# Layer-norm boundaries of a four-block graph network: graph 0's normed rows handed on tile by tile, and graph 1's first statistics moved behind graph 0's first parts

## The chip, the cores and the metric

The kernel runs on all 8 cores of one Trainium2 chip, each core with its own two graphs. The time is device microseconds of the slowest core, a median over runs.

## The reference, cut to what matters

There are 16 graphs of 512 nodes with 128 features, and one 512x512 adjacency matrix. Four blocks follow one another, each with a layer norm and a ReLU ahead and a residual addition behind:

```python
h = jnp.maximum(_layernorm(x, axis=-1), 0.0)
x = x + _L0_gnn_ref(h, adj, ...)   # batch norms over all 16 graphs
h = jnp.maximum(_layernorm(x, axis=-1), 0.0)
x = x + _L1_gnn_ref(h, adj, ...)   # two graph convolutions, then LSTM windows
h = jnp.maximum(_layernorm(x, axis=-1), 0.0)
x = x + _L2_gnn_ref(h, adj, ...)   # h + two graph convolutions, halved
h = jnp.maximum(_layernorm(x, axis=-1), 0.0)
x = x + _L3_gnn_ref(h, adj, adj, ...)  # Chebyshev-like step, masked attention, feed-forward
```

Each of blocks 1, 2 and 3 begins by multiplying the normed rows by the adjacency over the nodes (`einsum('ts,bsh->bth', adj, ...)`). The three places where a residual is added, normed and handed to that product are called boundary 1, 2 and 3 here.

## The kernel before

A core owns graphs 0 and 1 (index `k`). A graph's 512 nodes are NT = 4 tiles of 128 rows, one tile to 128 partitions; HALF = 2 tiles are a half. The five engines run lists of instructions in the order of the code, with semaphores between them; nothing is reordered.

At a boundary the work of a half is as follows.

- VectorE adds the residual (`x_added`, L1166 to L1182, L1173 at boundary 3), takes the statistics of two tiles (`half_stats`, L360), combines them (`half_moments`, L367) and writes variance and negated mean (L371, L372). The combining waits for the statistics by the semaphore `ln_stats`.
- GpSimd raises to the power -1/2 (L380) and multiplies to a bias (L385).
- ScalarE norms and applies the ReLU, one tile to an instruction (`act_norm_half`, L416), into `hn`. The second tile of the half raises `own_norm` by 1.
- VectorE waits for `own_norm`, copies the half into `hnH` with a rounded type (L1188), waits for that copy by `own_hi`, and subtracts to get the low part `hnL` (L1190). This is `half_split`. It raises `own_lo` by 1.
- TensorE runs `over_nodes_split`: for each of the four tiles m three products of 512 columns, low by high matrix (L434), high by low matrix (L435), high by high matrix (L436). It waits for `own_lo` at tiles 0 and 2, where `pe` is given.

`halves_normed` (L1192) writes VectorE's order out by hand, after `x_added(layer, 0, 0)`: statistics and moments of graph 0's first half; addition, statistics, moments of graph 0's second half; addition and statistics of graph 1's first half; split of graph 0's first half; moments of graph 1's first half; split of graph 0's second half; addition, statistics and moments of graph 1's second half; the two splits of graph 1.

What stands around it differs from one boundary to the next. At boundary 1 (LN_L1) TensorE has blocks of a matrix squaring (`pe_block`, L499 and L502) before the first product, between the products of the two graphs, and later. At boundary 2 (LN_L2) the last squaring's blocks end before the first product, and behind graph 0's product come the transposes of its normed rows (L450) and a product for the eigenvector (L1676). At boundary 3 (LN_L3) the transposes of graph k's four normed tiles stand between tiles 1 and 2 of its product (`between`), and behind graph 0's product come `self_product(0)` (L1716, then L442), which waits for ScalarE's copy of the transposed rows (`rows_T_kept`, L796), and `neighbour_product(0)` (L442), and only then graph 1's product. ScalarE's order at boundary 3 is: the norms of graph 0, the first half of graph 1, `rows_T_kept(0)`, `neighbours_kept(0)` (L800), the second half of graph 1, `self_kept(0)` (L804).

Of the kernel before, what the change touches and what calls it, by code (L numbers as in the profile page):

```python
# [9 lines left out]
F32 = mybir.dt.float32  # L10
F32R = mybir.dt.float32r
ALU = mybir.AluOpType
ACT = mybir.ActivationFunctionType
# [4 lines left out]
OWN = GRAPHS // CORES  # L18
NT = NODES // P
# [29 lines left out]
HALF = NT // 2  # L49
# [63 lines left out]
def build(nc, d, out):  # L113
    with ExitStack() as ctx:
        v, a, g, t = nc.vector, nc.scalar, nc.gpsimd, nc.tensor
# [25 lines left out]
        X = sb("X", [P, OWN, NT, D])  # L141
# [196 lines left out]
        def ln_of(table, j, i=None):  # L338
            at = LN_AT[j]
            return table[:, at:at + LN_TILES[j]] if i is None else table[:, at + i:at + i + 1]  # L340
# [15 lines left out]
        def half_stats(dve, j, k, half):  # L356

            dve.wait_ge(x_ok, (j - LN_L1) + 1)
            for i in range(HALF):
                last = v.bn_stats(ST[:, LN_AT[j] + i, :], X[:, k, HALF * half + i, :])  # L360
            last.then_inc(ln_stats, 1)
# [49 lines left out]
        def act_norm_half(act, j, k, half):  # L411

            act.wait_ge(ln_bias, j + 1)
            for i in range(HALF):
                at = HALF * half + i
                last = a.activation(hn[:, k, at, :], X[:, k, at, :], ACT.Relu, bias=ln_of(NBIAS, j, i), scale=ln_of(RSTD, j, i))  # L416
            last.then_inc(own_norm, 1)

        def kept(b):

# [2 lines left out]
        def over_nodes_split(ps, high, low, start=True, stop=True, pe=None, parts=0, low_ok=own_lo, between=None):  # L423

            for m in range(NT):
                if between and m == HALF:
                    between()
                if pe and m % 2 == 0:

                    pe.wait_ge(low_ok, parts + m // 2 + 1)  # L430
                if low_ok is lo_ok:

                    pe.wait_ge(mat_lo_pool if m < 2 else mat_lo_dve, m % 2 + 1)
                t.matmul(ps, low[:, m, :], matH[:, m, :], start=start and m == 0, stop=False)  # L434
                t.matmul(ps, high[:, m, :], matL[:, m, :], start=False, stop=False)  # L435
                last = t.matmul(ps, high[:, m, :], matH[:, m, :], start=False, stop=stop and m == NT - 1)  # L436
            return last
# [132 lines left out]
        with nc.Block() as block:  # L570
# [300 lines left out]
            def _(pool):  # L871
# [66 lines left out]
                for i in range(TILES - 1):  # L938

                    k, j = i // NT, i % NT  # L940
                    pool_rstd(pool, LN_X2 + i)
                    pool.wait_ge(ln_bias, LN_X2 + i + 1)
                    g.tensor_scalar(Z1[:, k, j, :], Z[:, k, j, :], ln_of(RSTD, LN_X2 + i), ln_of(NBIAS, LN_X2 + i), ALU.mult, ALU.add).then_inc(q_aff, 1)
                    pool.wait_ge(q_aff, i + 1)
                    g.tensor_tensor(Z1[:, k, j, :], Z1[:, k, j, :], row("L3_g2"), ALU.mult).then_inc(q_mul, 1)
                    pool.wait_ge(q_mul, i + 1)
                    g.tensor_tensor(x1[:, k, j, :], Z1[:, k, j, :], row("L3_be2"), ALU.add).then_inc(q_x2, 1)
                    if i < TILES - 2:
                        x2_shifted(i)
                    if i < OWN:  # L950
                        pool.wait_ge(own_norm, 2 * (2 * OWN + i + 1))
                        g.tensor_tensor(X[:, i], X[:, i], row4("L3_be3"), ALU.add).then_inc(xb_ok, 1)

                pool_power(pool, LN_X2 + TILES - 1)
# [7 lines left out]
            def _(dve):  # L962
# [203 lines left out]
                def x_added(layer, k, half):  # L1166

                    rows = slice(HALF * half, HALF * (half + 1))
                    if layer == 2:

                        dve.wait_ge(rows_T, 2 * OWN + 1 + k + 1)
                        dve.wait_ge(f_half, k + 1)
                        v.scalar_tensor_tensor(X[:, k, rows], bank_tiles(3 * k + 2)[:, rows, :], 0.5, X[:, k, rows], ALU.mult, ALU.add).then_inc(x_ok, 1)  # L1173
                        return
                    source = bank_tiles(3 * k)
                    if layer == 0 and k == 0:

                        dve.wait_ge(rows_T, half + 1)
                        source = bank_tiles(YT_BANK[half])
                    else:  # L1180
                        dve.wait_ge(rows_T, OWN + 1 if layer == 0 else OWN + 1 + k + 1)
                    v.tensor_tensor(X[:, k, rows], X[:, k, rows], source[:, rows, :], ALU.add).then_inc(x_ok, 1)  # L1182

                def half_split(layer, k, half):

                    rows = slice(HALF * half, HALF * (half + 1))
                    dve.wait_ge(own_norm, 2 * (OWN * layer + k) + half + 1)
                    v.tensor_copy(hnH[:, k, rows], hn[:, k, rows]).then_inc(own_hi, 1)  # L1188
                    dve.wait_ge(own_hi, 2 * (OWN * layer + k) + half + 1)
                    v.tensor_tensor(hnL[:, k, rows], hn[:, k, rows], hnH[:, k, rows].bitcast(F32), ALU.subtract).then_inc(own_lo, 1)  # L1190

                def halves_normed(layer, ln):  # L1192

                    half_stats(dve, ln, 0, 0)
                    half_moments(dve, ln)
                    x_added(layer, 0, 1)
                    half_stats(dve, ln + 1, 0, 1)
                    half_moments(dve, ln + 1)
                    x_added(layer, 1, 0)
                    half_stats(dve, ln + 2, 1, 0)  # L1200
                    half_split(layer, 0, 0)
                    half_moments(dve, ln + 2)
                    half_split(layer, 0, 1)
                    x_added(layer, 1, 1)
                    half_stats(dve, ln + 3, 1, 1)
                    half_moments(dve, ln + 3)
                    half_split(layer, 1, 0)
                    half_split(layer, 1, 1)
# [261 lines left out]
            def _(pe):  # L1470
# [167 lines left out]
                def layer2():  # L1638
                    pe_blocks(pe, (E_LN2[0] + 2, E_LN2[0] + NT))

                    def hn_T(k):
                        pe.wait_ge(x_ok, 2 * (OWN + k + 1))
                        pe.wait_ge(own_norm, 2 * (OWN + k + 1))
                        transposes(bank_tiles(3 * k), [hn[:, k, i, :] for i in range(NT)]).then_inc(f_hT, 1)

                    over_nodes_split(bank(1), hnH[:, 0], hnL[:, 0], pe=pe, parts=2 * OWN).then_inc(own_agg, 1)
                    hn_T(0)
                    vector(0)
                    over_nodes_split(bank(4), hnH[:, 1], hnL[:, 1], pe=pe, parts=2 * (OWN + 1)).then_inc(own_agg, 1)
                    hn_T(1)  # L1650
                    vector(1)
                    for k in range(OWN):
                        pe.wait_ge(f_hF, k + 1)
                        t.matmul(bank(3 * k + 2), w("L2_w1_loop"), hF[:, k, :], start=True, stop=False)
                        pe.wait_ge(own_kept, OWN + k + 1)
                        t.matmul(bank(3 * k + 2), w("L2_w1_neigh"), aggS[:, k, :], start=False, stop=True).then_inc(f_c1, 1)
                    for k in range(OWN):
                        pe.wait_ge(f_h1, k + 1)
                        to_node_major(bank_tiles(3 * k), h1F[:, k, :], w("L2_w2_neigh")).then_inc(f_z, 1)
                    for k in range(OWN):  # L1660
                        t.matmul(bank(3 * k + 1), w("L2_w2_loop"), h1F[:, k, :], start=True, stop=False)
                    pe.wait_ge(nd_ok, 1)
                    t.matmul(bank(EIG[0])[:, 0:1], ones[:], num, start=True, stop=True).then_inc(nd_ps, 1)
                    for k in range(OWN):
                        pe.wait_ge(f_zl, k + 1)
                        over_nodes_split(bank(3 * k + 1), zH[:, k], zL[:, k], start=False).then_inc(f_c2, 1)
                    for k in range(OWN):
                        pe.wait_ge(f_o, k + 1)
                        transposes(bank_tiles(3 * k + 2), [oF[:, k, i * P:(i + 1) * P] for i in range(NT)]).then_inc(rows_T, 1)
                    keep_warm(bank(EIG[1]), 10)  # L1670
# [33 lines left out]
                        projected(1, part)  # L1704

                def rows_transposed(k):
                    pe.wait_ge(own_norm, 2 * (2 * OWN + k + 1))
                    transposes(bank_tiles(2 + k), [hn[:, k, i, :] for i in range(NT)]).then_inc(f_hT, 1)

                def neighbours(k, between=None):  # L1710
# [223 lines left out]
```

## Time and profile before

| | us |
|---|---|
| median of 3 runs | 310.93 |
| lowest, highest | 310.76, 350.9 |
| the profiled execution's own time | 310.93 |
| its span, slowest core (core 3) | 309.1 |
| spans of the 8 cores | 307.9 to 309.1 |
| TensorE busy | 294.0 (95%) |
| VectorE busy | 211.6 (68%) |
| ScalarE busy | 200.5 (65%) |
| GpSimd busy | 91.0 (29%) |

The span runs from the first to the last instruction of the core; the execution's own time has 1.8 us more around it. Matmuls are pipelined, so their recorded durations overlap: a product of 512 columns is recorded with 0.39 us, and in an undisturbed series the next one starts 0.23 us after it. In all rows times are microseconds from the span's start; PE is TensorE, PEld its weight loads, DVE VectorE, ACT ScalarE, POOL GpSimd.

### The profile page before, as it was taken

What the parts mean: (1) busy time and instruction counts of PE and PEld (TensorE: products, weight loads), DVE (VectorE), ACT (ScalarE), POOL (GpSimd) and SP (SyncE); (2) the same over time, 40 slices, a digit from 0 to 9 for tenths busy, and PEclk for the clock granted to TensorE, in tenths of its full rate; (3) what the DMA queues carried; (4) which work ended last, traced back from release to release, by engine and by line L of the source; (5) the groups of instructions that cost most, each with busy time, mean ns of one, the idle gap of its engine ahead of it and who ended that gap; (6) DMA issues with size and microseconds to landing.
All of it is one profiled execution on the core that took longest, in us unless ns stands there. A gap on an engine that the chain in (4) does not pass through costs nothing.

```text
span 309.1 us, 4984 instructions; the slowest of 8 cores (307.9 to 309.1 us)
## 1 busy us (share of the span) xinstructions
PE 294.0 (95%) x1651; PEld 216.7 (70%) x1651; DVE 211.6 (68%) x751; ACT 200.5 (65%) x428; POOL 91.0 (29%) x149
## 2 busy tenths in 40 slices
PE   8899999999998999999999999989979998999991
PEld 8886666666664444778568999966768866777781
DVE  0889976986576876761044566796557888899866
ACT  1667776579347887655385666776234289999850
POOL 0558987563100000220000011040022320285561
PEclk9999999999999999999999999999999999999998
DMA  7799900000000000000000000000000048400001
GB/s 191 192 304 293 359 19 1 1 0 2 0 0 0 0 2 2 0 0 2 0 0 0 0 2 1 2 1 0 2 1 0 2 106 199 105 2 2 1 3 68
DMA packets 4393, 14.43 MB, mean 47 GB/s; under 512 B 656, under 2 KB 1168, under 8 KB 3984
## 3 DMA queue, kind: packets, MB, share of 16 engines
q1 hardware_dynamic: 4368, 14.12, 16.2%
q8 instruction: 13, 0.21, 0.3%
q14 instruction: 12, 0.10, 0.1%
HBM read 10.45 MB, written 0.52 MB: 35 GB/s over the span
## 4 chain that ended last, share of the span: by engine, by line
PE 73%; ACT 10%; DVE 10%; DMA 3%; issue 1%; POOL 1%; POOLq 0%; DVEq 0%; ACTq 0%
PE PS L1544 9%; PE PS L1529 9%; PE PS L1604 9%; PE PS L434 8%; PE PS L436 8%; PE PS L435 8%; ACT SM L822 5%; PE PS L1615 4%; ACT PT L834 4%; PE PS L450 3%; PE PS L499 3%; PE PS L442 3%; DMA front<-in_front 3%; DVE ST L360 1%; PE PS L1729 1%
## 5 line engine op out<-in xcount | busy, mean ns | idle before, releaser
L380 POOL TENSOR_TENSOR AFFINE<-VE,MHALF 128x2 f32<-128x2 f32 (+3 forms) x36 | 32.1, 892 | 91.5 <-DVE NMEAN L372 46.3
L434 PE MATMUL PS<-mats,hnL 128*128 128x512 f32 x88 | 41.2, 468 | 2.8 <-DVE hnL L1190 2.6
L436 PE MATMUL PS<-mats,hnH 128*128 128x512 f32 x88 | 34.6, 393 | 0.0
L435 PE MATMUL PS<-mats,hnH 128*128 128x512 f32 x88 | 34.4, 391 | 0.0
L406 ACT ACTIVATE hn<-XR,AFFINE 128x128 f32<-128x128 f32 x56 | 23.1, 484 | 14.9 <-POOL AFFINE L393 14.8
L724 ACT ACTIVATE GA<-PS,GB 128x128 f32<-128x128 f32 (+3 forms) x72 | 25.6, 425 | 7.4 <-PE PS L1615 4.0
L1529 PE MATMUL PS<-aggS,W 128*128 128x512 f32 x64 | 30.0, 593 | 0.0
L499 PE MATMUL PS<-powers 128*128 128x512 f32 x96 | 28.2, 425 | 0.7 <-ACT powers L529 0.7
L1544 PE MATMUL PS<-hr,W 128*128 128x512 f32 x64 | 27.7, 593 | 0.2 <-ACT hr L682 0.2
L682 ACT ACTIVATE hr<-H,AFF 128x512 f32<-128x512 f32 x32 | 24.2, 805 | 3.1 <-PE PS L1544 2.6
L672 ACT ACTIVATE H<-PS,front 128x512 f32<-128x512 f32 x32 | 20.0, 675 | 8.3 <-PE PS L1529 8.3
L434 PEld LDWEIGHTS PS<-mats,hnL 128*128 128x128 f32 x88 | 16.6, 188 | 10.6 <-DVE hnL L1190 3.9
L1355 DVE CUSTOM_DVE_ANT_0 SM<-PS,adjN,NS 128x512 f32<-128x512 f32 x32 | 22.6, 746 | 1.7 <-PE PS L450 1.0
L1544 PEld LDWEIGHTS PS<-hr,W 128*128 128x128 f32 x64 | 12.1, 190 | 15.2 <-issue 12.6
L822 ACT ACTIVATE SM<-SM,MN 128x512 f32<-128x512 f32 x32 | 22.7, 715 | 0.0
L499 PEld LDWEIGHTS PS<-powers 128*128 128x128 f32 x96 | 17.1, 189 | 5.6 <-issue 1.4
L1084 DVE BATCH_NORM_STATS2 bst<-H 128x6 f32<-128x512 f32 x32 | 20.4, 679 | 0.5 <-ACT H L672 0.4
L435 PEld LDWEIGHTS PS<-mats,hnH 128*128 128x128 f32 x88 | 16.6, 188 | 5.9 <-issue 3.2
L878 POOL TENSOR_TENSOR hnL<-hn,hnH 128x512 fp32r<-128x512 f32 x13 | 16.8, 1292 | 11.2 <-DVE hnH L990 11.2
L436 PEld LDWEIGHTS PS<-mats,hnH 128*128 128x128 f32 x88 | 16.5, 188 | 3.9
L1053 DVE TENSOR_TENSOR aggS<-PS,dinvB 128x512 f32<-128x512 f32 x16 | 10.9, 683 | 11.7 <-PE PS L436 11.1
L450 PE MATMUL PS<-front,SM 128*128 128x128 f32 x128 | 16.9, 275 | 1.9 <-ACT PT L834 1.9
(274 smaller groups left out, 628.6 us busy)
## 6 DMA issues: line engine op xcount, KB each, us to landing
XR<-in_x SPq DMA_DIRECT2D x7, 512.0 KB, 12.5
W<-in_blocks SPq DMA_DIRECT2D x1, 3008.0 KB, 26.1
powers<-qk SPq DMA_DIRECT2D x12, 128.0 KB, 2.4
mats<-qk SPq DMA_DIRECT2D x12, 128.0 KB, 2.4
front<-in_front SPq DMA_DIRECT2D x1, 1112.5 KB, 7.8
adjN<-in_adjN SPq DMA_DIRECT2D x1, 1024.0 KB, 10.8
ROW<-in_rows SPq DMA_DIRECT2D x1, 704.0 KB, 18.2
X<-in_x SPq DMA_DIRECT2D x1, 512.0 KB, 8.6
```

The source lines that it names most:

```text
L380: g.tensor_tensor(ln_of(RSTD, j), ln_of(VE, j), MHALF[:, 0:LN_TILES[j]], ALU.pow).then_inc(ln_rstd, 1)
L434: t.matmul(ps, low[:, m, :], matH[:, m, :], start=start and m == 0, stop=False)
L435: t.matmul(ps, high[:, m, :], matL[:, m, :], start=False, stop=False)
L436: last = t.matmul(ps, high[:, m, :], matH[:, m, :], start=False, stop=stop and m == NT - 1)
L450: last = t.transpose(ps[:, i, :], x, ident)
L499: last = t.matmul(bank(EIG[n % 2]), eig_src(s)[:, m, r * P:(r + 1) * P], eig_src(s)[:, m, :], start=m == 0, stop=m == NT - 1 and s >= DOUB ...
L682: a.activation(hr[:, i % 2, h, :], H1[:, h, b, :], ACT.Relu, bias=AFF[:, 2 + h:3 + h], scale=AFF[:, h:h + 1]).then_inc(hr_ok, 1)
L724: a.activation(GA[:, k, gate, 0:width], gate_bank(k, n, gate), ACT.Tanh if gate == 2 else ACT.Sigmoid, bias=GB[:, 4 * (p - 1) + gate:4 * ( ...
L822: a.activation(SM[:, q % 3, h, :], SM[:, q % 3, h, :], ACT.Exp, bias=MN[:, q % 3, h:h + 1], scale=-1.0, accum_out=SUM[:, q // 2, n % HEADS ...
L1529: last = t.matmul(bank(2 + 2 * (b % 2) + h), w("L0_W1", h), aggS[:, b % 2, :], start=True, stop=True)
L1544: last = t.matmul(to, w("L0_W2", h), hr[:, i % 2, h, :], start=h == 0, stop=h == 1)
L1604: last = t.matmul(gate_bank(k, n, gate), w("L1_Wih", 4 * (p - 1) + gate), src, start=s == 0 or j == 0, stop=s == 0)
```

## The change

ScalarE raises `own_norm` at every tile (so 4 to a graph instead of 2, and the other waits on it are renumbered with `NT`). `half_split` works in steps of one tile for graph 0 (`k == 0`) and in steps of a half for graph 1; `own_hi` and `own_lo` are raised by the number of tiles. TensorE waits for `own_lo` at each tile. In `halves_normed` the split of graph 0's first half is moved ahead of the statistics of graph 1's first half. All of it holds at the three boundaries.

```diff
             for i in range(HALF):
                 at = HALF * half + i
-                last = a.activation(hn[:, k, at, :], X[:, k, at, :], ACT.Relu, ...)
-            last.then_inc(own_norm, 1)
+                a.activation(hn[:, k, at, :], X[:, k, at, :], ACT.Relu, ...).then_inc(own_norm, 1)
...
-                if pe and m % 2 == 0:
+                if pe and low_ok is own_lo:
+
+                    pe.wait_ge(own_lo, 2 * parts + m + 1)
+                elif pe and m % 2 == 0:
 
                     pe.wait_ge(low_ok, parts + m // 2 + 1)
...
                 def half_split(layer, k, half):
 
-                    rows = slice(HALF * half, HALF * (half + 1))
-                    dve.wait_ge(own_norm, 2 * (OWN * layer + k) + half + 1)
-                    v.tensor_copy(hnH[:, k, rows], hn[:, k, rows]).then_inc(own_hi, 1)
-                    dve.wait_ge(own_hi, 2 * (OWN * layer + k) + half + 1)
-                    v.tensor_tensor(hnL[:, k, rows], hn[:, k, rows], hnH[:, k, rows].bitcast(F32), ALU.subtract).then_inc(own_lo, 1)
+                    width = 1 if k == 0 else HALF
+                    for first in range(HALF * half, HALF * (half + 1), width):
+                        rows = slice(first, first + width)
+                        done = NT * (OWN * layer + k) + first + width
+                        dve.wait_ge(own_norm, done)
+                        v.tensor_copy(hnH[:, k, rows], hn[:, k, rows]).then_inc(own_hi, width)
+                        dve.wait_ge(own_hi, done)
+                        v.tensor_tensor(hnL[:, k, rows], hn[:, k, rows], hnH[:, k, rows].bitcast(F32), ALU.subtract).then_inc(own_lo, width)
...
                     x_added(layer, 1, 0)
+                    half_split(layer, 0, 0)
                     half_stats(dve, ln + 2, 1, 0)
-                    half_split(layer, 0, 0)
                     half_moments(dve, ln + 2)
                     half_split(layer, 0, 1)
```

## Rows read from the trace of the kernel before

**Rows 1.** The page: busy time by engine, the granted clock in 40 slices.
```profile
PE 294.0 (95%) x1651; PEld 216.7 (70%) x1651; DVE 211.6 (68%) x751; ACT 200.5 (65%) x428; POOL 91.0 (29%) x149
...
PEclk9999999999999999999999999999999999999998
```

**Rows 2.** Chain that ended last, boundary 1: start, us, what.
```profile
132.33 0.50 PE PS L434
```

**Rows 3.** Timeline, boundary 1: start, us, engine, instruction, idle before and releaser.
```profile
130.47 0.88 ACT L416 ACTIVATE hn<-X,AFFINE 128x128 f32<-128x128 f32 x2 [0.23 <-POOL AFFINE L385]
...
130.69 0.42 DVE L1182 TENSOR_TENSOR X<-X,PS 128x256 f32<-128x256 f32 x1
...
131.14 0.49 DVE L360 BATCH_NORM_STATS2 ST<-X 128x6 f32<-128x128 f32 x2
...
131.54 0.28 DVE L1188 CAST hnH<-hn 128x256 fp32r<-128x256 f32 x1
...
131.83 0.22 PE L502 MATMUL PS<-eyes 128*128 128x128 f32 x1
131.85 0.43 DVE L1190 TENSOR_TENSOR hnL<-hn,hnH 128x256 fp32r<-128x256 f32 x1
...
132.20 0.24 DVE L367 BATCH_NORM_AGGREGATE MV<-ST 128x2 f32<-128x6 f32 x2
...
132.55 0.16 DVE L372 TENSOR_SCALAR NMEAN<-MV 128x2 f32<-128x2 f32 x1
...
133.51 0.42 DVE L1182 TENSOR_TENSOR X<-X,PS 128x256 f32<-128x256 f32 x1
```

**Rows 4.** Timeline, boundary 1, graph 1's second half.
```profile
136.09 0.88 ACT L416 ACTIVATE hn<-X,AFFINE 128x128 f32<-128x128 f32 x2 [1.41 <-POOL AFFINE L385]
...
137.33 0.42 DVE L1190 TENSOR_TENSOR hnL<-hn,hnH 128x256 fp32r<-128x256 f32 x1
...
137.81 0.19 PEld L434 LDWEIGHTS PS<-mats,hnL 128*128 128x128 f32 x1 [0.45 <-DVE hnL L1190]
```

**Rows 5.** Timeline, boundary 2: the first product, and graph 1's tile 2.
```profile
205.35 0.50 PE L434 MATMUL PS<-mats,hnL 128*128 128x512 f32 x1 [0.97 <-DVE hnL L1190]
...
205.69 0.40 PE L435 MATMUL PS<-mats,hnH 128*128 128x512 f32 x1
...
210.34 0.43 DVE L1190 TENSOR_TENSOR hnL<-hn,hnH 128x256 fp32r<-128x256 f32 x1
...
210.82 0.19 PEld L434 LDWEIGHTS PS<-mats,hnL 128*128 128x128 f32 x1
...
211.23 0.39 PE L435 MATMUL PS<-mats,hnH 128*128 128x512 f32 x1
```

**Rows 6.** Timeline, boundary 3.
```profile
231.73 0.50 PE L434 MATMUL PS<-mats,hnL 128*128 128x512 f32 x1 [1.31 <-DVE hnL L1190]
...
233.19 0.88 ACT L416 ACTIVATE hn<-X,AFFINE 128x128 f32<-128x128 f32 x2 [1.01 <-POOL AFFINE L385]
...
233.98 0.58 ACT L796 ACTIVATE aggS<-PS 128x512 f32<-128x512 f32 x1
...
235.15 0.50 PE L1716 MATMUL PS<-bias_rows,minus_rows 2*128 2x512 f32 x1
...
236.98 0.43 DVE L1190 TENSOR_TENSOR hnL<-hn,hnH 128x256 fp32r<-128x256 f32 x1
...
239.21 0.48 PE L434 MATMUL PS<-mats,hnL 128*128 128x512 f32 x1
```

**Rows 7.** Groups by line and shape, VectorE: busy us, mean ns.
```profile
L982 DVE TENSOR_TENSOR mats<-front,mats 128x128 fp32r<-128x128 f32 x4 | 0.9, 286 | 0.0
...
L978 DVE CAST mats<-front 128x128 fp32r<-128x128 f32 x4 | 0.6, 219 | 0.0
```

**Rows 8.** Timeline, end of the LSTM: a 128-wide VectorE operation and the next.
```profile
200.48 0.29 DVE L1231 TENSOR_TENSOR CC<-IG,FC 128x128 f32<-128x128 f32 x1
...
200.69 0.41 DVE L1182 TENSOR_TENSOR X<-X,PS 128x256 f32<-128x256 f32 x1
```

More of the change, by code:

```diff
@@ L415, in act_norm_half @@
                 at = HALF * half + i
-                last = a.activation(hn[:, k, at, :], X[:, k, at, :], ACT.Relu, bias=ln_of(NBIAS, j, i), scale=ln_of(RSTD, j, i))
-            last.then_inc(own_norm, 1)
+                a.activation(hn[:, k, at, :], X[:, k, at, :], ACT.Relu, bias=ln_of(NBIAS, j, i), scale=ln_of(RSTD, j, i)).then_inc(own_norm, 1)
         def kept(b):
@@ L950, in _ @@
                     if i < OWN:
-                        pool.wait_ge(own_norm, 2 * (2 * OWN + i + 1))
+                        pool.wait_ge(own_norm, NT * (2 * OWN + i + 1))
                         g.tensor_tensor(X[:, i], X[:, i], row4("L3_be3"), ALU.add).then_inc(xb_ok, 1)
@@ L1642, in hn_T @@
                         pe.wait_ge(x_ok, 2 * (OWN + k + 1))
-                        pe.wait_ge(own_norm, 2 * (OWN + k + 1))
+                        pe.wait_ge(own_norm, NT * (OWN + k + 1))
                         transposes(bank_tiles(3 * k), [hn[:, k, i, :] for i in range(NT)]).then_inc(f_hT, 1)
@@ L1706, in rows_transposed @@
                 def rows_transposed(k):
-                    pe.wait_ge(own_norm, 2 * (2 * OWN + k + 1))
+                    pe.wait_ge(own_norm, NT * (2 * OWN + k + 1))
                     transposes(bank_tiles(2 + k), [hn[:, k, i, :] for i in range(NT)]).then_inc(f_hT, 1)
```

## The prediction, made before the changed kernel was run

> **What bounds the kernel now.** I read the page first: TensorE is busy for 95% of a span of 309.1 us, and the granted clock is at its higher level (2.4 GHz) in practically all of the 40 slices [rows 1]. So only stretches in which TensorE waits can give time back, and a wait that is added costs in full if it falls on TensorE. The second view is the chain of waits. It runs through matmuls for most of the span. At the three layer-norm boundaries it leaves TensorE for VectorE and comes back with the first low-part product, which is recorded with 0.50 us as the first one after a wait [rows 2]. The third view is the timeline of each boundary. TensorE idles before the first product for 0.97 us at boundary 2 and 1.31 us at boundary 3, each time for `hnL` [rows 5, 6]. At boundary 1 it has squaring work until 132.05 (131.83 + 0.22) and starts at 132.33, so only 0.28 us can be had there [rows 2, 3]. The reader should also see the second wait: at 137.81 TensorE waits 0.45 us for the low part of graph 1's second half, which was ready at 137.75. That comes from ScalarE's norm at 136.09, which waited 1.41 us for GpSimd, which in turn follows VectorE's statistics of that half [rows 4]. So graph 1's last half is on the path at boundary 1. At boundary 2 it nearly is: its low part is ready at 210.77 and the weight load starts at 210.82, without making the matmuls late [rows 5].
>
> **VectorE's new order, priced.** Two halves of a step matter: what a dependent and what an independent successor costs. A dependent one starts about 0.03 after the end (131.54 + 0.28, next at 131.85). An independent one starts about 0.08 before the end (131.85 + 0.43, next at 132.20) [rows 3]; for 128 columns it is 0.29 long and the next starts after 0.21 [rows 8]. A split of a half therefore took 132.20 - 131.54 = 0.66. A one-tile split takes 0.219 + 0.03 for the copy and 0.286 - 0.08 for the subtraction [rows 7], so 0.455, and two take 0.91: the half costs 0.25 more.
>
> Graph 1's first half: from its addition (130.69) to its combined moments (132.20) were 1.51. Now the addition is followed by an independent copy after 0.35 (as the other 0.43 us operation), then 0.91, then statistics with a dependent successor, 0.49 + 0.03. That is 1.78, so its moments come 0.27 later: the wait for `ln_stats`, which the split covered, is now bare. Graph 1's second half: `NMEAN` moves to 132.82, the copy of graph 0's tile 2 starts 0.08 before its end, at 132.90 (the norm of that tile ended long before), two one-tile splits end at 133.81, and the addition that stood at 133.51 stands about 0.29 later. So **graph 1 is 0.27 late in its first half and 0.29 in its second**, on an engine that had nothing idle between these rows except some 0.2 before the split of graph 0's second half, already used up here.
>
> Graph 0's first tile: ScalarE's pair at 130.47 takes 0.88, its first tile about 0.48, so it is there at 130.95 and the copy can start at 130.69 + 0.35 = 131.04. The low part ends 0.25 + 0.29 later, at 131.58, against 131.85 + 0.43 = 132.28: **0.70 earlier**. The other boundaries have the same spacing.
>
> **Boundary 1.** TensorE starts at 132.05 instead of 132.33, gains up to 0.28 on graph 0, and gives it back: graph 1's second half comes 0.29 later, so the product at 137.81 starts at 138.10. Sum: **+0.29**. Behind it all of the chain is matmuls, which follow.
>
> **Boundary 2.** TensorE starts near 204.65, not 205.35. Tile 2's low part is subtracted after the late moments, and ends about 0.15 before its old time, so graph 0 is left with some 0.2 of gain. Graph 1's second low part moves from 210.77 to 211.06. The weight load then waits until 211.11, and after a real wait the second product follows at 0.34, not 0.23 (205.35 to 205.69): 211.45 instead of 211.23 [rows 5]. Sum: **+0.22**.
>
> **Boundary 3.** The transposes between tiles 1 and 2 cover the late tile 2, so graph 0's product ends about 0.67 earlier. But next is L1716, which waits for ScalarE's copy of the transposed rows, and ScalarE has the norm of graph 1's first half ahead of it, now at 233.19 + 0.27 = 233.46. The copy follows at 234.25, ends at 234.83, and L1716 starts at 234.88 instead of 235.15 [rows 6]. TensorE stands idle for some 0.4 just before. Graph 1's second half was ready at 236.98 + 0.43 = 237.41 and will be at 237.70, while its matmul tile 2 ran at 239.21 and will run 0.27 earlier [rows 6], so that lateness hides. Sum: **-0.27**.
>
> **Edits at nothing.** Six more copies and six more subtractions in all are counted above. ScalarE's 12 more signals ride on instructions that run anyway; taken at 0, at most a few hundredths each, of which only the last half of graph 1 would be on the path. TensorE's waits at tiles 1 and 3 of each product: the old wait at tile 2 moved a weight load by about 0.06 and no matmul when it was already met, so 0; twelve of them at 0.06 are 0.7 if nothing covered them, but in graph 0 the idle time before the next wait does. GpSimd's renumbered waits are met long before. No DMA or DMA queue is touched.
>
> **Sum**: +0.29 + 0.22 - 0.27 = **+0.24 us**. The profiled execution took 310.93, the same as the median, with 1.8 around its span; forecast 311.2, which is no change.
>
> **The unknown costs.** Whether the copy may start before the PSUM-reading addition is finished is not shown: between 0.35 and 0.45 after it. The later value adds 0.10 at each boundary, 311.5. I take 0.35, as the subtraction of the same length shows it. The one-tile split: below, half of a half's 0.66, which is a split for nothing; above, both operations waiting for the end of the one in front, 0.57. Rows 7 and 8 are of this very width, so I take 0.455.
>
> **Rivals.**
> (a) *Splitting is nearly free and graph 0's head start counts.* With 0.33 a tile the first moments move by 0.02, the second addition comes 0.2 earlier; boundaries 1 and 2 give 0.2 each and boundary 3 about 0.5: 310.0. For it speaks that TensorE really waits before each first product; against it the mean of 286 ns at 128 columns beside 0.43 at 256 [rows 7, 3]. Chance 0.18.
> (b) *VectorE operations in a row don't overlap when they are short.* Each one-tile split takes 0.57, the addition 0.45: from 130.69 to the second addition 0.45 + 1.14 + 0.52 + 0.35 + 0.19 + 1.14 = 3.79, against 2.82 before, so 0.97 late. Boundary 1 pays 0.97, boundary 2 about 0.9, boundary 3 has lost its gain and pays about 0.1: 312.9, slower. It decides as soon as the successor of a one-tile subtraction starts later than its end. Against it: 0.29 long, next after 0.21 [rows 8]. Chance 0.12.
> The Trainium skill, page "VectorE: DVE Perf Modes", section "The DRAIN you can't avoid", has this as a rule: the next operation does not start until the pipe has emptied. By it the time would be rival (b)'s; the rows of before, with successors 0.08 before the end, speak against it where nothing waits.
> (c) *The per-tile signals reach no one in time.* If TensorE's start is no earlier anywhere (copies held by ScalarE's signal), only the lateness stays: 0.29, 0.22 and 0.1 or so at boundary 3: 311.5. ScalarE's first tile at 130.95 against a copy at 131.04 leaves only 0.09. Chance 0.08.
> (d) *The longer idle before L1716 or graph 1's tile 2 lowers the granted clock.* Waits of 0.97 and 1.31 didn't [rows 5, 6, 1]. If it did for one boundary, some 5 us of matmuls would take twice as long, 316 and more. Chance 0.02.
>
> **The numbers.** My own sum has 0.60, and its own range is 310.8 to 311.7. The 80% range takes in (a) and (c) and leaves out (b) and (d): **310.0 to 312.1**. What a measurement here can tell from no change is about 2%, some 6.2 us. Faster by more than that would need more than all TensorE idle time at the boundaries: 0.01. Slower, by (d) or something unseen: 0.02. Within: 0.97.
>
> **What would show it.** Right: first low-part product of each boundary 0.3, 0.7, 0.7 earlier after its predecessors; the addition of graph 1's second half 3.1 after that of its first instead of 2.8; TensorE's wait inside graph 1's product at boundary 1 grown from 0.45 to about 0.9, and a new one at boundary 2 of about 0.5; a new idle of 0.3 to 0.4 ahead of L1716. Wrong: one-tile pairs far from 0.455, or a stretch between boundaries that isn't as long as before.

## The result, and the profile after

The changed kernel takes 311.49 us in the median of 13 runs (310.98 to 312.11), the kernel before 310.85 in as many. The ratio is 1.0020, with a 95% interval of 1.0011 to 1.0029: about 0.6 us slower. That is no change by the 2% measure, but it is clear of zero (0.3 to 0.9 us by the interval), and more than the 0.24 us of the forecast. (The ratios and intervals leave out the few runs in which one die ran at a lower clock; the medians are of all runs.)

The page of the changed kernel, from its slowest core (core 7): span, busy times, granted clock.

```profile
span 309.7 us, 5008 instructions; the slowest of 8 cores (308.0 to 309.7 us)
...
PE 295.0 (95%) x1651; PEld 216.7 (70%) x1651; DVE 212.5 (69%) x763; ACT 200.3 (65%) x428; POOL 90.9 (29%) x149
...
PEclk9999999999999999999999999999999999999998
```

The clock is where it was [rows 1], and VectorE has the 12 instructions more that were counted. But the kernel has 24 more in all, not 12. The other 12 come up below.

**First tile and second addition.** Timeline of the changed kernel at boundary 1, the lines that answer to [rows 3].

```profile
130.76 0.41 DVE L1184 TENSOR_TENSOR X<-X,PS 128x256 f32<-128x256 f32 x1
...
131.09 0.22 DVE L1193 CAST hnH<-hn 128x128 fp32r<-128x128 f32 x1
...
131.35 0.29 DVE L1195 TENSOR_TENSOR hnL<-hn,hnH 128x128 fp32r<-128x128 f32 x1
131.56 0.22 DVE L1193 CAST hnH<-hn 128x128 fp32r<-128x128 f32 x1
...
131.81 0.29 DVE L1195 TENSOR_TENSOR hnL<-hn,hnH 128x128 fp32r<-128x128 f32 x1
...
131.98 0.45 PE L436 MATMUL PS<-mats,hnL 128*128 128x512 f32 x1
132.02 0.48 DVE L360 BATCH_NORM_STATS2 ST<-X 128x6 f32<-128x128 f32 x2
...
132.53 0.25 DVE L367 BATCH_NORM_AGGREGATE MV<-ST 128x2 f32<-128x6 f32 x2
...
133.89 0.41 DVE L1184 TENSOR_TENSOR X<-X,PS 128x256 f32<-128x256 f32 x1
```

The copy starts 0.33 after the addition (0.35 was assumed), a one-tile split takes 131.56 - 131.09 = 0.47 (0.455), and the two additions are 133.89 - 130.76 = 3.13 apart, against 2.82 before: graph 1's second half is 0.31 late (0.29).

**Graph 1's last low part.** The chain of waits of the changed kernel, boundary 1: start, us, what. DVEq is VectorE's queue.

```profile
136.46 0.89 ACT hn L416 x2
...
137.38 0.02 DVEq L1192
137.40 0.04 issue
137.44 0.30 DVE hnH L1193
137.75 0.03 issue
137.78 0.02 DVEq L1194
137.80 0.04 issue
137.84 0.44 DVE hnL L1195
138.28 0.04 issue
138.32 0.50 PE PS L436
```

ScalarE's norm starts at 136.46 and ends at 137.34. The copy starts 0.10 later and the subtraction 0.40 after the copy; before, it was 0.03 (136.97 to 137.00) and 0.33 (137.00 to 137.33), the subtraction at 137.33 being the one in [rows 4]. The copy of the kernel before:

```profile
137.00 0.29 DVE L1188 CAST hnH<-hn 128x256 fp32r<-128x256 f32 x1 [1.34 <-ACT hn L416]
```

Here are the 12 uncounted instructions. Line 1192, a wait, has six of them, and line 1194 has six more:

```profile
L1192 DVEq EVENT_SEMAPHORE  x6: 21/21/21, 135.2 to 237.6; - x6
```

They stand ahead of the copies and subtractions of graph 1 alone, 3 boundaries x 2 halves x 2, which are those that raise a semaphore by 2 (`then_inc(own_hi, width)` with a width of 2). For the copies and subtractions that raise by 1 no such record stands on these lines.

**The three boundaries as a ledger.** The profiles are of different cores, whose spans differ by up to 1.7 us in one execution, so I compare stretches between events. Boundary 1's toll is the time from the first residual addition of boundary 1 to that of boundary 2; the LSTM lies in it too, but all of it follows TensorE. Boundary 2's goes on to the first addition of boundary 3, and boundary 3's from there to the second L1716 (L1721 in the changed kernel). The four marks in the kernel before, and the same four in the changed kernel:

```profile
127.89 0.42 DVE L1182 TENSOR_TENSOR X<-X,PS 128x256 f32<-128x256 f32 x1 [1.13 <-PE PS L450]
...
200.69 0.41 DVE L1182 TENSOR_TENSOR X<-X,PS 128x256 f32<-128x256 f32 x1
...
227.28 0.42 DVE L1173 SCALAR_TENSOR_TENSOR X<-PS,X 128x256 f32<-128x256 f32 x1 [5.18 <-PE PS L450]
...
240.78 0.50 PE L1716 MATMUL PS<-bias_rows,minus_rows 2*128 2x512 f32 x1
```

```profile
127.95 0.42 DVE L1184 TENSOR_TENSOR X<-X,PS 128x256 f32<-128x256 f32 x1 [1.13 <-PE PS L452]
...
201.19 0.41 DVE L1184 TENSOR_TENSOR X<-X,PS 128x256 f32<-128x256 f32 x1
...
228.15 0.42 DVE L1175 SCALAR_TENSOR_TENSOR X<-PS,X 128x256 f32<-128x256 f32 x1 [5.19 <-PE PS L452]
...
241.35 0.49 PE L1721 MATMUL PS<-bias_rows,minus_rows 2*128 2x512 f32 x1
```

| us against the kernel before | boundary 1 | 2 | 3 | sum | timed (difference of medians) | ratio, 95% interval |
|---|---|---|---|---|---|---|
| forecast | +0.29 | +0.22 | -0.27 | +0.24 | | |
| changed kernel | +0.44 | +0.37 | -0.30 | +0.51 | +0.64 | 1.0020 (1.0011 to 1.0029) |
| e_inc1: all raises by 1 | +0.32 | +0.23 | -0.28 | +0.27 | +0.25 | 1.0010 (1.0000 to 1.0019) |
| e_inc2: before, raises by 2 | +0.28 | +0.19 | +0.06 | +0.53 | +0.40 | 1.0015 (1.0006 to 1.0024) |
| e_move: before, the move alone | +0.20 | +0.11 | -0.05 | +0.26 | +0.26 | 1.0010 (1.0001 to 1.0019) |
| e_tiles: changed, without the move | +0.41 | +0.35 | -0.19 | +0.57 | +0.63 | 1.0021 (1.0012 to 1.0030) |
| e_sig: before, signals and waits by tile | +0.01 | -0.03 | -0.02 | -0.04 | +0.19 | 1.0003 (0.9994 to 1.0012) |
| v_last | -0.30 | -0.01 | +0.01 | -0.30 | -0.26 | 0.9988 (0.9979 to 0.9997) |
| v_all | -0.28 | -0.25 | -0.27 | -0.80 | -0.75 | 0.9973 (0.9963 to 0.9984) |
| v_swap | -0.30 | -0.07 | -0.45 | -0.82 | -0.77 | 0.9973 (0.9962 to 0.9984) |
| v_all_swap | -0.27 | -0.25 | -0.67 | -1.19 | -1.22 | 0.9961 (0.9948 to 0.9973) |

Each stretch is worked out as for the changed kernel: 201.19 - 127.95 = 73.24 against 200.69 - 127.89 = 72.80, and so on. Medians are against the runs of the kernel before on the same chip. The stretches don't depend on which core was slowest: on the eight cores of the kernel before they are 72.78 to 72.81, 26.53 to 26.59 and 13.49 to 13.52, and on those of the changed kernel 73.22 to 73.26, 26.95 to 26.97 and 13.20 to 13.24.

### The profile page after: what moved, and what is told of

Its sections match the earlier page's. It is cut to its first block, busy times and chain, and to the rows that moved or that the text cites. A ratio compares the mean times of both kernels' runs of the same rounds, so it can differ in the third digit from the quotient of the medians.

```text
span 309.7 us, 5008 instructions; the slowest of 8 cores (308.0 to 309.7 us)
## 1 busy us (share of the span) xinstructions
PE 295.0 (95%) x1651; PEld 216.7 (70%) x1651; DVE 212.5 (69%) x763; ACT 200.3 (65%) x428; POOL 90.9 (29%) x149
## 4 chain that ended last, share of the span: by engine, by line
PE 68%; DVE 12%; ACT 11%; DMA 3%; POOL 2%; issue 2%; POOLq 0%; DVEq 0%; ACTq 0%
PE PS L1549 9%; PE PS L1534 9%; PE PS L1609 9%; PE PS L436 7%; PE PS L438 7%; PE PS L437 6%; ACT SM L824 5%; PE PS L1620 4%; ACT PT L836 4%; PE PS L452 3%; PE PS L444 3%; DMA front<-in_front 3%; PE PS L501 2%; DVE ST L360 2%; POOL AFFINE L380 2%
```

## The experiments

**e_inc1: the raise by 2 taken away.** `PIECES` lists the parts of a graph's split; `split_by` counts how many there have been up to a tile. Graph 0 has four, graph 1 two.

```diff
-                        done = NT * (OWN * layer + k) + first + width
+                        done = split_by(OWN * layer + k, first + width - 1)
...
-                        v.tensor_copy(hnH[:, k, rows], hn[:, k, rows]).then_inc(own_hi, width)
+                        v.tensor_copy(hnH[:, k, rows], hn[:, k, rows]).then_inc(own_hi, 1)
                         dve.wait_ge(own_hi, done)
-                        v.tensor_tensor(hnL[:, k, rows], ...).then_inc(own_lo, width)
+                        v.tensor_tensor(hnL[:, k, rows], ...).then_inc(own_lo, 1)
...
-                    pe.wait_ge(own_lo, 2 * parts + m + 1)
+                    pe.wait_ge(own_lo, split_by(parts // 2, m))
```

> The changed kernel, but the two half-wide splits of graph 1 raise own_hi and own_lo by 1 instead of 2 (thresholds counted to match). Theory A (graph 1's last low part is late, and 0.13 of that lateness is the separate queue instruction that a raise by 2 brings ahead of copy and subtraction): the DVEq rows vanish, copy to subtraction is 0.33 again instead of 0.40, graph 1's last low part comes 0.13 earlier at boundaries 1 and 2, boundary 3 is as in the changed kernel; about 311.2, 0.26 below the changed kernel and 0.3 above the kernel before. Rival B (the raise by 2 costs nothing on the path and the excess over the forecast came from TensorE's added waits): time as the changed kernel, 311.5.

Measured: 310.84 against 310.59, so 0.25 above the kernel before, where theory A said 0.3; this chip's runs of the kernel before are lower, and so is the time. Its chain of waits at the same place:

```profile
135.94 0.89 ACT hn L416 x2
...
136.86 0.31 DVE hnH L1201
...
137.19 0.44 DVE hnL L1203
...
137.67 0.50 PE PS L443
```

The queue's rows are gone. From the start of the norm to TensorE's restart it is 137.67 - 135.94 = 1.73; in the changed kernel it was 138.32 - 136.46 = 1.86, before 137.81 - 136.09 = 1.72. So the raise by 2 cost 0.13 here, and the tolls of boundaries 1 and 2 fall by 0.12 and 0.14, that of boundary 3 by nothing. What is left, +0.32, +0.23 and -0.28, is the forecast's ledger. The two kernels were timed at ratios of 1.0010 and 1.0020, in intervals that overlap from 1.0011 to 1.0019; so the traces show this, and the timing alone would not. On all eight cores boundary 2 takes 26.81 to 26.84 in e_inc1 and 26.95 to 26.97 in the changed kernel.

**e_inc2: the same cost put into the kernel before.**

```diff
-                    pe.wait_ge(low_ok, parts + m // 2 + 1)
+                    pe.wait_ge(low_ok, (parts + m // 2 + 1) * (2 if low_ok is own_lo else 1))
...
-                    v.tensor_copy(hnH[:, k, rows], hn[:, k, rows]).then_inc(own_hi, 1)
-                    dve.wait_ge(own_hi, 2 * (OWN * layer + k) + half + 1)
-                    v.tensor_tensor(hnL[:, k, rows], ...).then_inc(own_lo, 1)
+                    v.tensor_copy(hnH[:, k, rows], hn[:, k, rows]).then_inc(own_hi, 2)
+                    dve.wait_ge(own_hi, 2 * (2 * (OWN * layer + k) + half + 1))
+                    v.tensor_tensor(hnL[:, k, rows], ...).then_inc(own_lo, 2)
```

> The kernel before, with own_hi and own_lo raised by 2 instead of 1 at every half and all waits on them doubled; nothing else. Theory A: 24 separate queue instructions appear, each copy and subtraction of a split starts some 0.07 later after its wait, TensorE's restart in graph 1's product at boundary 1 moves 0.13 to 0.2 (last half of graph 1) plus what the earlier splits push the second addition back; boundary 2 about the same, boundary 3 starts 0.13 later: 0.3 to 0.8 above the kernel before, 311.2 to 311.6. Rival B: as the kernel before within 0.1.

Measured: 310.99 against 310.59, so 0.40 above, in the 0.3 to 0.8 of theory A. Nothing but the size of the raises and of the counts waited for differs, and the copy-to-subtraction time is 0.38 where nothing else is waited for (0.31 in [rows 3]):

```profile
130.99 0.28 DVE L1188 CAST hnH<-hn 128x256 fp32r<-128x256 f32 x1
131.37 0.42 DVE L1190 TENSOR_TENSOR hnL<-hn,hnH 128x256 fp32r<-128x256 f32 x1
```

Two such delays, in the subtractions of graph 0's two halves, lie ahead of graph 1's second addition, which stands 2.95 after its first instead of 2.82. Two more, behind ScalarE's norm, complete the 0.28 of boundary 1. At boundary 3 they move only TensorE's start, by 0.08.

**e_move and e_tiles: the two parts of the change, one at a time.** e_move is the kernel before with the moved line alone; e_tiles is the changed kernel with that line back at its old place.

```diff
                     x_added(layer, 1, 0)
+                    half_split(layer, 0, 0)
                     half_stats(dve, ln + 2, 1, 0)
-                    half_split(layer, 0, 0)
```

> The kernel before, with only the move: the split of graph 0's first half ahead of graph 1's first statistics, halves whole. Theory A (what counts is VectorE's order): the copy must wait for both tiles of ScalarE, so it starts at 131.38 on boundary 1 instead of 131.54, TensorE starts 0.16 earlier, graph 1's moments come 0.37 later and its second addition 0.17 later. Boundary 1 +0.17, boundary 2 +0.1, boundary 3 -0.16: 0.1 above the kernel before, 311.0. Rival C (the move alone is the harm, since it bares the wait for the statistics): +0.5 or more. Rival D (the move alone helps): below the kernel before by 0.2 or more.

> The changed kernel with the old order: graph 1's first statistics stand ahead of the split of graph 0's first half, which is still done tile by tile. Theory A (the one-tile pairs alone make graph 1 late, with or without the move): first product 0.2 before the old time instead of 0.7, graph 1's moments 0.28 late, second addition 0.3 late; boundaries as in the changed kernel (+0.46, +0.36, -0.29): 311.5, as the changed kernel. Rival C (the move is what makes graph 1 late): graph 1's rows as in the kernel before, time 310.9 or less.

Measured: e_move 310.85, 0.26 above, where 0.1 was expected; e_tiles 311.22, 0.63 above, as expected. With whole halves the moved copy waits for both of ScalarE's tiles, VectorE idles 0.28 there, and the additions are 133.02 - 130.03 = 2.99 apart. Boundaries 1 and 2 came out as worked out (+0.20 and +0.11 for +0.17 and +0.1). Boundary 3 gained 0.05 instead of 0.16: GpSimd's powers ran longer there, 0.84 and 0.81 us instead of 0.70, and ScalarE's norms followed late. The same power and VectorE's copy of a half beside it, in the kernel before and then in e_move:

```profile
232.18 0.70 POOL L380 TENSOR_TENSOR AFFINE<-VE,MHALF 128x2 f32<-128x2 f32 x1 [0.92 <-DVE NMEAN L372]
...
232.21 0.32 DVE L1188 CAST hnH<-hn 128x256 fp32r<-128x256 f32 x1
```

```profile
229.90 0.84 POOL L380 TENSOR_TENSOR AFFINE<-VE,MHALF 128x2 f32<-128x2 f32 x1 [0.43 <-DVE NMEAN L372]
...
232.17 0.29 DVE L1188 CAST hnH<-hn 128x256 fp32r<-128x256 f32 x1
...
232.20 0.81 POOL L380 TENSOR_TENSOR AFFINE<-VE,MHALF 128x2 f32<-128x2 f32 x1 [0.98 <-DVE NMEAN L372]
```

Over all cores of all eleven traces, 30 of 1056 such powers take 0.81 to 0.85. In each of them VectorE's copy of a half starts 0.00 to 0.04 before the power, or 0.51 to 0.52 after its start. Where the copy starts 0.01 to 0.03 after it instead, the copy takes 0.31 to 0.33 and the power 0.70. In e_move all eight cores have the long powers at boundary 3, but only core 5 at boundary 1 and only cores 4 and 5 at boundary 2, and there their tolls are about 0.13 and 0.10 above those of the other cores. So an order that moves a copy by a few hundredths of a us can put it upon GpSimd's power and cost about 0.1; what the two operations contend for is not shown.

e_tiles settles the rival that the move is the harm: without it graph 1's second addition is just as late (133.30 - 130.18 = 3.12), and the tolls of boundaries 1 and 2 stay. Boundary 3 was expected at -0.29 and came out at -0.19: the move buys the 0.11 between this and the changed kernel, and costs 0.03 and 0.02 at the other two. The times, 0.63 and 0.64 above the kernel before, don't tell the two apart.

**e_sig: what the forecast took at nothing.** ScalarE's signals and TensorE's waits by tile in the kernel before.

```diff
-                last = a.activation(hn[:, k, at, :], ...)
-            last.then_inc(own_norm, 1)
+                a.activation(hn[:, k, at, :], ...).then_inc(own_norm, 1)
...
-                if pe and m % 2 == 0:
+                if pe and (m % 2 == 0 or low_ok is own_lo):
```

> The kernel before with only the edits that the forecast took at nothing: ScalarE raises own_norm at each tile (other waits renumbered) and TensorE waits for own_lo at each tile instead of every second one; splits whole, order as before, raises by 1. Theory A (these are free): each boundary as in the kernel before within 0.03, time within 0.15 of it. Rival B (TensorE's twelve added waits or ScalarE's twelve signals cost 0.03 to 0.06 each on the path): 0.3 to 0.7 above it.

Measured: 311.06 against 310.87, ratio 1.0003 with 1 inside the interval, and tolls of +0.01, -0.03 and -0.02. The difference of the medians is 0.04 more than was expected; the ratio of the runs shows no cost, nor does the trace. The added waits of TensorE were already met here, as splits are whole.

**Versions that bring graph 1's last low part earlier.** If what is given back is lost at graph 1's last low part, that one should come by tile as well. v_last does only this: it has the old order and whole halves elsewhere, with ScalarE's signals and TensorE's waits by tile. v_all does it for every split of the changed kernel. All raises are by 1. Their lists of parts (first tile, tiles):

```diff
+        PIECES = (((0, 2), (2, 2)), ((0, 2), (2, 1), (3, 1)))                               # v_last, old order
+        PIECES = (((0, 1), (1, 1), (2, 1), (3, 1)), ((0, 1), (1, 1), (2, 1), (3, 1)))       # v_all
```

> The kernel before in its order and with whole halves, except that graph 1's second half is split tile by tile (signals of ScalarE by tile, all raises by 1). Theory A (the cost sits in the arrival of graph 1's last low part, and a tile's worth of it can be had there for nothing): TensorE restarts without a wait in graph 1's product at boundary 1, 0.29 gained; boundaries 2 and 3 unchanged. 0.3 below the kernel before. Rival (tile-wise work helps only at the first product of a boundary): no gain.

> The changed kernel with graph 1 split tile by tile too and every raise 1. Theory A: the lateness of graph 1's second addition stays (3.13 between the additions), but its first low part then comes one tile early, so graph 0's head start is no longer given back: boundary 1 -0.3, boundary 2 -0.24, boundary 3 -0.28 against the kernel before; 0.8 below it. Rival (twelve more short operations on VectorE make it later still): as the changed kernel or slower.

Both as theory A said: 310.27 against 310.53, and 309.78. In v_last TensorE goes from graph 1's tile 1 to its tile 2 without a wait, 0.22 after the product in front:

```profile
136.81 0.29 DVE L1203 TENSOR_TENSOR hnL<-hn,hnH 128x128 fp32r<-128x128 f32 x1
...
137.33 0.39 PE L445 MATMUL PS<-mats,hnH 128*128 128x512 f32 x1
...
137.55 0.39 PE L443 MATMUL PS<-mats,hnL 128*128 128x512 f32 x1
```

In v_all the additions are still 133.17 - 130.04 = 3.13 apart, so graph 1 is as late on VectorE as in the changed kernel, and the time is 1.4 us better (0.75 below the kernel before instead of 0.64 above, each on its own chip). At boundary 1 v_last, whose first product starts when it always did, gains as much as v_all (0.30 and 0.28): there graph 0's head start is worth nothing. At boundary 2, where v_last has nothing to gain, the head start of 0.71 is worth 0.25.

v_swap and v_all_swap also turn ScalarE's order round at boundary 3, and v_swap has the parts `(((0, 1), (1, 1), (2, 2)), ((0, 2), (2, 1), (3, 1)))`:

```diff
                     act_norm_half(act, LN_L3 + 1, 0, 1)
+                    rows_T_kept(0)
                     act_norm_half(act, LN_L3 + 2, 1, 0)
-                    rows_T_kept(0)
```

> The changed kernel with graph 0's first half and graph 1's second half tile by tile, the two halves between them whole, raises by 1; and at boundary 3 ScalarE copies graph 0's transposed rows before it norms graph 1's first half. Theory A: the additions are 2.87 apart instead of 3.13; boundary 1 -0.29, boundary 2 -0.04, boundary 3 -0.48, since L1716 no longer waits for ScalarE: 0.8 below the kernel before. Rival (ScalarE's order was not what held L1716): boundary 3 -0.28, 0.6 below.

> All splits tile by tile, raises by 1, and ScalarE's swapped order at boundary 3. Theory A: boundary 1 -0.3, boundary 2 -0.24, boundary 3 -0.6: 1.1 below the kernel before. Rival (ScalarE's order was not what held L1716): 0.8 below, as without the swap.

Measured: 309.76 and 309.31 against 310.53, so 0.77 and 1.22 below; theory A said 0.8 and 1.1, the rival 0.6 and 0.8. The intervals of v_all and v_all_swap overlap, so what the swap is worth is read from the tolls. The wait that the swap removes, in the changed kernel first, then L1729 of v_all_swap, which is the same instruction:

```profile
235.12 0.57 ACT L798 ACTIVATE aggS<-PS 128x512 f32<-128x512 f32 x1
...
235.74 0.49 PE L1721 MATMUL PS<-bias_rows,minus_rows 2*128 2x512 f32 x1 [0.33 <-ACT aggS L798]
```

```profile
232.12 0.60 ACT L805 ACTIVATE aggS<-PS 128x512 f32<-128x512 f32 x1 [1.00 <-PE PS L459]
...
232.61 0.87 ACT L416 ACTIVATE hn<-X,AFFINE 128x128 f32<-128x128 f32 x2
...
233.46 0.49 PE L1729 MATMUL PS<-bias_rows,minus_rows 2*128 2x512 f32 x1
```

The copy now ends 0.74 before L1729, which starts behind TensorE's own work, and boundary 3's toll goes from -0.27 (v_all) to -0.67. v_all_swap beats both kernels: 0.9961 of the kernel before.

## Why the prediction was right, and where it was off

The measured 311.49 lies in the range, the sign was right, and the likeliest case is what happened; its size was less than half of the measured one.

- **VectorE's new order**: right. Copy after 0.33 for 0.35, one-tile split 0.47 for 0.455, second addition 0.31 late for 0.29.
- **Graph 0's first low part 0.70 earlier**: right. It ended 4.39 after the first addition and now ends 131.64 - 127.95 = 3.69 after it. TensorE's first product at boundary 1 starts 4.03 after that mark instead of 4.44, which is 0.41 and more than the 0.28 I allowed: it begins before the squaring's last recorded matmul is over. At boundaries 2 and 3 it starts 0.72 earlier, for 0.7.
- **Boundary 1** (+0.29 forecast, +0.44 measured) and **boundary 2** (+0.22, +0.37): the mechanism was right, graph 1's last low part holds TensorE. The wait of the weight loads inside graph 1's product at boundary 1 grew from 0.45 to 0.93 [rows 4], as forecast (about 0.9), and at boundary 2 there is a new one of 0.79, for 0.5 forecast (0.65 in e_inc1). That the size at boundary 1 matches is partly luck. The forecast let TensorE keep its head start until graph 1's second half, and with 0.41 of it and the raises by 2 named below, the wait would have been longer. But two waits that it hadn't foreseen come first, for the low parts of graph 0's tile 2 and graph 1's tile 0, and leave 0.08 of the 0.41 (graph 1's first product starts 8.21 after the mark, before 8.29). They don't change the sum, as the last wait sets it. All in the timeline of the changed kernel:

```profile
133.56 0.19 PEld L436 LDWEIGHTS PS<-mats,hnL 128*128 128x128 f32 x1 [0.40 <-DVE hnL L1195]
...
136.16 0.19 PEld L436 LDWEIGHTS PS<-mats,hnL 128*128 128x128 f32 x1 [0.22 <-DVE hnL L1195]
...
138.32 0.19 PEld L436 LDWEIGHTS PS<-mats,hnL 128*128 128x128 f32 x1 [0.93 <-DVE hnL L1195]
...
211.76 0.19 PEld L436 LDWEIGHTS PS<-mats,hnL 128*128 128x128 f32 x1 [0.79 <-DVE hnL L1195]
```

- **The step that failed** is under "edits at nothing": it priced instructions, signals and TensorE's waits, but not that graph 1's copies and subtractions, otherwise unchanged, now raise by 2. That term is 0.12 to 0.14 at each of boundaries 1 and 2 (e_inc1), and accounts for the gap between forecast and traces there; with it removed the ledger is within 0.03 of the forecast at each boundary. The changed kernel's timed 0.64 is another 0.13 above its ledger's 0.51, which lies inside the interval. The edit was in the diff, and its price had no row in the trace of before.
- **Boundary 3** (-0.27, -0.30): right, with the L1716 wait in its place and 0.33 long in the row above.
- **Signals and waits by tile at 0**: right, as far as e_sig shows it.
- **Rivals**: (a) is out, a one-tile split costs 0.47 and not 0.33; v_all comes near its time (0.75 below the kernel before, for 0.9) by another way, and without all of the head start counting. (b) is out: in the rows above a one-tile subtraction of 0.29 at 131.81 is followed by the statistics at 132.02, 0.08 before its end. By the rule of the Trainium skill, page "VectorE: DVE Perf Modes", section "The DRAIN you can't avoid", as applied there, the successor waits for the pipe to empty; the trace disagrees for one that waits for nothing. The same section adds that a next operation that is not held starts earlier, and by that the trace agrees. (c) is out: the first low part was early. (d) is out: the granted clock didn't fall.

## What to carry to other kernels

A head start at a stage's first product is worth only what the wait for the stage's last part leaves of it (nothing at boundary 1, 0.25 of 0.7 us at boundary 2): before splitting the first half finer, look which low part ends the last wait, and split that one (v_last has 6 instructions more than the kernel before where the change has 24, and gains 0.3 us where the change loses 0.6). When one counter serves parts of different sizes, count parts and not tiles, so that every raise stays 1. And an engine with slack can still hold the bound one by its order alone, as ScalarE's norm ahead of the copy did at boundary 3 (0.4 us).

## What the runs showed of the hardware

A copy or subtraction that raises its semaphore by 2 has its wait put into a separate instruction of VectorE's queue, 0.02 us long, and starts 0.07 us later after what it waits for than one that raises by 1 (0.40 instead of 0.33 from copy to subtraction, 0.38 instead of 0.31 in e_inc2). The Trainium skill, page "Perfetto Trace Analysis", section "Identifying Dependency Chains", says that such separate instructions may be put ahead of one that waits for several engines; here each of the twelve stands ahead of an instruction that waits for one semaphore, and what brings it is the size of the raise. Which part of the 0.07 is the queue's instruction and which the engine's restart isn't shown.
